# The batch loop of an attention core, written out on every engine

### What does this kernel compute?

```python
q, k, v = x @ w_q.T, x @ w_k.T, x @ w_v.T
mem_out = _retrieve(q, memories, memory_norms)
scores = jnp.einsum('bhqd,bhkd->bhqk', qh, kh) * hd ** (-0.5)
scores = jnp.where(causal, scores, jnp.float32(-1000000000.0))
local_out = jnp.einsum('bhqk,bhkd->bhqd', softmax(scores), vh)
attn = (g * mem_out + (1.0 - g) * local_out) @ w_o.T
...
x = x + 0.5 * ffn(layernorm(x))
x = x + attn(layernorm(x))
x = x + 0.5 * ffn(layernorm(x))
```

### What does the change do?

The loop instruction around the first three turns is replaced on each of the five engines by a loop of the generating program, so that every turn has instructions of its own. `b` is then a constant, and so are the semaphore values and the addresses made from it. The steps of a turn, their order, and the last turn are unchanged. At `G == 0` SyncE now leaves out a wait that was already met on the first pass.

```diff
@@ block.sync
-            with sp.Fori(0, B - 1) as b:
-                core_turn(b)
-            core_turn(B - 1, True)
+            for b in range(B):
+                core_turn(b, b == B - 1)
@@ block.gpsimd
-            with pool.Fori(0, B - 1) as b:
-                core_turn(b)
-            core_turn(B - 1, True)
+            for b in range(B):
+                core_turn(b, b == B - 1)
@@ ScalarE
-            with act.Fori(0, B - 1) as b:
-                core_turn(b)
-            core_turn(B - 1, True)
+            for b in range(B):
+                core_turn(b, b == B - 1)
@@ VectorE
-            with dve.Fori(0, B - 1) as b:
-                core_turn(b)
-            core_turn(B - 1, True)
+            for b in range(B):
+                core_turn(b, b == B - 1)
@@ TensorE
-            with pe.Fori(0, B - 1) as b:
-                core_turn(b)
-            core_turn(B - 1, True)
+            for b in range(B):
+                core_turn(b, b == B - 1)
```

### What did one profiled run look like?

One profiled execution on the slowest core, in us unless ns is written; L12 is line 12 of the kernel. 1 busy time (PEld: TensorE's weight loads), 2 busy tenths in 40 slices (PEclk: granted clock), 3 DMA queues, 4 the chain that ended last, 5 costly groups with the idle time before them and its releaser, 6 DMA issues.

```text
span 1362.7 us, 24829 instructions
## 1 busy us (share of the span) xinstructions
PE 1280.9 (94%) x8247; PEld 899.1 (66%) x8296; DVE 802.2 (59%) x1572; ACT 605.1 (44%) x938; POOL 382.4 (28%) x557
## 2 busy tenths in 40 slices
PE   6999999999999978999999989999998999999998
PEld 5878787787878756444444434444433888888887
DVE  5554564555555368788878878888872333333331
ACT  5354342525153330466656656666666233222222
POOL 2342332324131420222222222222222333223223
PEclk9999999998999989799999999999999999999999
DMA  8020201102020354944444554654000111110100
GB/s 279 1 68 19 70 28 51 62 17 78 1 77 5 93 121 64 126 72 72 72 72 81 87 83 69 84 91 76 10 10 24 40 31 31 31 31 15 31 15 16
DMA packets 90669, 78.44 MB, mean 58 GB/s; under 512 B 28348, under 2 KB 79548, under 8 KB 90300
## 3 DMA queue, kind: packets, MB, share of 16 engines
q1 hardware_dynamic: 90376, 77.08, 27.2%
q10 hardware_dynamic: 192, 0.02, 0.0%
HBM read 47.29 MB, written 29.38 MB: 56 GB/s over the span
## 4 chain that ended last, share of the span: by engine, by line
PE 76%; issue 9%; DVE 6%; ACT 3%; POOL 2%; DMA 2%; SPq 2%; POOLq 0%; DVEq 0%; ACTq 0%
PE big L510 22%; PE bank L534 14%; PE bank L1687 10%; PE bank L1653 9%; PE big L1672 9%; PE bank L510 6%; DVE part_mx L1356 2%; PE bank L491 2%; DMA v_groups<-va 2%; ACT PT L1115 1%; DVE X L1294 1%; PE bank L1650 1%; POOL gT_l L654 1%; SPq L747 1%; PE bank L1700 1%
## 5 line engine op out<-in xcount | busy, mean ns | idle before, releaser
L1356 DVE TENSOR_REDUCE part_mx<-bank 128x1 f32<-128x512 f32 (+2 forms) x576 | 365.3, 685 | 80.4 <-PE bank L1653 78.6
L1115 ACT ACTIVATE PT<-big 128x1024 f32<-128x1024 f32 (+3 forms) x384 | 298.8, 809 | 226.9 <-PE big L1672 224.0
L1653 PE MATMUL bank<-K,Q 96*128 96x128 bf16 (+2 forms) x1280 | 202.3, 268 | 12.9 <-DVE part_mx L1356 3.8
L582 ACT ACTIVATE silu<-big 128x512 f32<-128x512 f32 x128 | 76.7, 599 | 291.2 <-PE big L510 283.1
L940 POOL TENSOR_SCALAR_AFFINE_SELECT PT<-PT 128x256 f32<-128x256 f32 x256 | 103.6, 408 | 345.3 <-ACT PT L1115 342.7
L1672 PE MATMUL big<-Q,K 99*128 99x512 bf16 (+3 forms) x768 | 189.8, 331 | 10.3 <-issue 6.4
L1653 PEld LDWEIGHTS bank<-K,Q 96*128 96x128 bf16 x1280 | 101.1, 99 | 140.3 <-DVE part_mx L1356 80.8
L1687 PE MATMUL bank<-PT,Vg 128*32 128x512 f32 (+3 forms) x1536 | 165.1, 502 | 1.5 <-ACT PT L1115 1.3
L534 PE MATMUL bank<-wd_h,gT_h 128*128 128x256 f32 x512 | 152.5, 298 | 4.8 <-DVE rest L1227 2.9
L534 PE MATMUL bank<-wd_l,gT_h 128*128 128x256 f32 x512 | 148.7, 290 | 0.0
L534 PE MATMUL bank<-wd_h,gT_l 128*128 128x256 f32 x512 | 148.6, 290 | 0.0
(11 more groups left out here) (211 smaller groups left out, 2103.3 us busy)
## 6 DMA issues: line engine op xcount, KB each, us to landing
Q<-q_parts SPq DMA_DIRECT2D x192, 64.0 KB, 4.7
K<-k_parts SPq DMA_DIRECT2D x96, 128.0 KB, 5.2
v_groups<-va SPq DMA_DIRECT2D x32, 256.0 KB, 2.3
Vg<-v_groups SPq DMA_DIRECT2D x16, 512.0 KB, 7.8
X<-in_x SPq DMA_DIRECT2D x8, 512.0 KB, 9.5
o_groups<-Lg SPq DMA_DIRECT2D x16, 256.0 KB, 2.0
o_in<-o_groups SPq DMA_DIRECT2D x32, 128.0 KB, 2.4
out<-X SPq DMA_DIRECT2D x8, 512.0 KB, 2.9
```

The costliest lines, as they stand in the source:

```text
L582: act.activation(silu[:, j % 2, :], half(j % 2), ACT.Silu).then_inc(f.silu_done.sem, 1)
L1115: act.activation(PT[:, h0:h0 + 2, 0:w], st[:, :, 0:w], ACT.Exp, scale=SCALE).then_inc(p_done.sem, 1)
L1356: dve.tensor_reduce(part_mx[:, g % 2, col:col + (nh - 1) * CT + 1:CT, slot], s, AX.X, ALU.max).then_inc(ring_free.sem, 1)
L1653: last = pe.matmul(s[:, j * nk * P:(j + 1) * nk * P], Q[g][0:PARTS, qt // CT, h0 + j, qt % CT * P:(qt % CT + 1) * P], K[g][0:PARTS, h0 + j ...
```

### How fast was the old version?

| | |
|---|---|
| median time | 1361.15 us |
| profiled execution's own time | 1364.47 us |
| its span | 1362.7 us |
| granted clock of TensorE, mean | 0.977 |
| instructions | 24829 |
| TensorE (PE) busy | 1280.9 us, 94% |
| TensorE weight loads (PEld) busy | 899.1 us, 66% |
| VectorE (DVE) busy | 802.2 us, 59% |
| ScalarE (ACT) busy | 605.1 us, 44% |
| GpSimd (POOL) busy | 382.4 us, 28% |

### What was expected?

The prediction took TensorE to bound the attention core. From 1361.15 us it took 8.2 us, 7.2 us for two jumps back and 1 us for low clock and register work, giving about 1353 us, range 1348.5 to 1357.5 us.

### Did it help?

Run time went down by 0.85%.

With the turns written out the kernel took 1349.66 us (median of 6 runs, 1349.37 to 1350.57) against 1361.44 us (median of 6 runs, 1358.24 to 1363.81): a ratio of 0.9915, with a 95% interval of 0.9901 to 0.9929, 11.8 us faster.

What follows compares the result with a forecast made beforehand.

Steps and rivals of the forecast that it cites:

- 7.2 us for the jumps back: TensorE at the ends of turns 0 and 1: without the jump back, 3.71 + 3.50 = 7.2 us go.
- 1 us for the rest: On TensorE's path: an estimated 1 us for the rest of the low clock and register work on the way.
- a wait for another engine "that long": After TensorE's idle stretches at the jumps: the next work waits for nothing else as long, so the saving holds.
- only what delays TensorE counts: Attention core: TensorE is busy for nearly all of each turn and the other engines wait for it.
- The way to a slower kernel: Written-out turns fetched badly beside loads: two more 3.4 us stops per turn, 20 us, about 1373 us; slower by over 0.5%: 0.05.

### Why was the prediction right, and which term was too small?

**Forecast and outcome.** The prediction was 1353 us, in a range of 1348.5 to 1357.5 us: 7.2 us for the jumps back and 1 us for the rest, all on TensorE's own path. The 1349.66 us measured lie inside the range, 3.3 us below the forecast. The mechanism was right for TensorE's jump; the sum missed a slower VectorE, in two ways told below.

**The main cause.** The kernel became 11.8 us faster (1361.44 to 1349.66 us) chiefly because TensorE no longer jumps back over a turn of its program, and VectorE, whose own slow jump lay in the shadow of TensorE's, doesn't either. Each of TensorE's two jumps was one branch instruction of 3.8 and 3.3 us on the engine that bounds the core, and with what came behind it cost 4.28 and 3.82 us; these 8.1 us are most of the 11.0 us by which the attention core got shorter. With every engine but TensorE written out both stops stayed whole (14.66 and 15.01 us from the last output copy of a turn to the first of the next, against 10.63 us without a jump). With one jump in place of two, one stop was left, where the jump was.

**It is the far target, not the branch.** The prediction named the jump as the cause of an idle stretch that the profile only calls "issue". With a loop of one pass around each turn, whose branches on TensorE fall through in 74 to 93 ns, the core took the 474.6 us of the written-out kernel. TensorE's seven-pass loop in the next layer, 491 instructions long, jumps back in 207 to 240 ns with no instruction packet in 220 us; a turn has 2257 instructions. The Trainium skill ("Runtime: NRT & Kernel Launch", section Instruction fetch mechanics) warns of this: a taken branch to a target outside the current window of two blocks forces a fetch. The trace agrees: TensorE's queue brings one instruction packet during each of its stops, and VectorE's queue one during each of VectorE's. That the fetch is what fills the stop follows from these coincidences; no run changed the fetch alone.

**The size of the stop was right.** The prediction took the same steps of TensorE after a jump (6.91 and 6.70 us) and where turn 2 runs on into the last turn (3.20 us) and got 7.2 us for both. Measured to a later point, and against the kernel without jumps, the two cost 8.1 us. The 0.9 us between are the sum of three differences. First the clock: after each stop it was granted at its lower level of 1.2 GHz for 3.4 us (from 683.8 and from 810.1 us), and the end of this stretch lay behind the point to which the prediction measured. The eight products there took 1.47 and 1.22 us where they take 1.06 us at the full clock, 0.6 us in all. Neither stretch is there after the change. Second the base: in the 3.20 us TensorE still waits 1.14 us for VectorE's scaling, and after the change it waits 0.68 us and does the same steps in 2.94 us; that is 0.5 us for both jumps. Third, 0.2 us the other way, since the transposes start 0.08 us later after the last output copy than they did. In before, behind the first stop and where turn 2 runs on:

```profile
686.33 1.47 PE L1687 MATMUL bank<-PT,Vg 128*32 128x512 f32 x8
...
935.07 0.82 PE L1653 MATMUL bank<-K,Q 96*128 96x128 bf16 x6 [1.14 <-DVE Lg L1389]
```

**The term that was too small.** One microsecond was added for the rest of the low clock and for register work on the way. It should have been 3.8 us: the 0.9 us just told, 2.7 us inside the three turns, and 0.2 us at the loop's exit. The 2.7 us come from VectorE's program in the loop. With only TensorE written out a turn took 111.95 us, with all engines but TensorE 111.17 us, with none 112.08 us: so about 0.8 of the 0.9 us a turn belongs to the other four engines. With only TensorE and VectorE written out it is all gone (111.13 us).

Register work alone is not enough to explain it. With turn 0 written out and a loop over turns 1 and 2, the loop's turns on VectorE hold the same 380 instructions, and a turn lost only 0.2 us. Most of the 0.9 us sits at two places of a turn, where VectorE's next instruction comes 0.3 us late: at a reciprocal of the first group (already at the register instruction ahead of it) and at a reduction of the last. VectorE in the loop (before) at both, with the same reciprocal in the second group between them, and then written out (after):

```profile
588.56 0.22 DVE L1364 TENSOR_REDUCE rmx<-part_mx 128x16 f32<-128x64 f32 x1
589.02 0.26 DVE L1385 RECIPROCAL rden<-bank 128x16 f32<-128x16 f32 x1 [0.24 <-issue]
...
619.19 0.22 DVE L1364 TENSOR_REDUCE rmx<-part_mx 128x16 f32<-128x64 f32 x1
619.33 0.25 DVE L1385 RECIPROCAL rden<-bank 128x16 f32<-128x16 f32 x1
...
670.94 0.22 DVE L1364 TENSOR_REDUCE rmx<-part_mx 128x16 f32<-128x64 f32 x1
671.40 1.89 DVE L1356 TENSOR_REDUCE part_mx<-bank 128x4 f32<-128x512 f32 x3 [0.25 <-issue]
...
583.99 0.22 DVE L1361 TENSOR_REDUCE rmx<-part_mx 128x16 f32<-128x64 f32 x1
584.13 0.25 DVE L1382 RECIPROCAL rden<-bank 128x16 f32<-128x16 f32 x1
...
665.83 0.22 DVE L1361 TENSOR_REDUCE rmx<-part_mx 128x16 f32<-128x64 f32 x1
665.96 1.88 DVE L1353 TENSOR_REDUCE part_mx<-bank 128x4 f32<-128x512 f32 x3
```

The first reciprocal starts 0.46 us after the reduction in the loop and 0.14 us after it written out, and TensorE's wait for the scaling falls from 0.56 us to nothing there. In the other three groups of the same loop it follows after 0.14 us, with the same register instruction in between. Counted in the trace of before, the two late instructions are 256 apart, in each turn. That points to where the instructions lie in the program rather than to what they compute, but it is argued and not shown. The prediction had ruled out a wait for another engine "that long", which held, and put too little on many short ones.

**What hid behind the stop.** The prediction held that only what delays TensorE counts, and priced only TensorE's jump. VectorE jumps too, with 2.8 to 3.0 us to its next instruction. While TensorE stood still that cost next to nothing. With TensorE alone written out it came to light as 1.5 and 1.6 us between the turns, and the kernel took 1354.74 us. With VectorE written out as well it took 1349.28 us. ScalarE, GpSimd and SyncE resume within 0.35 us of their jumps and don't matter. A change on TensorE alone, costed from TensorE's stop, would have been overrated: the core won 5.4 us and not 8.1. That the forecast did not suffer from this was luck as far as the sum goes: the change happened to write out VectorE as well.

**The danger that did not come.** The way to a slower kernel was that the longer program would be fetched badly beside the loads, with more stops of 3.4 us. There is none: TensorE has no wait for "issue" from 552 to 935 us, and instruction packets fell from 101 to 91. The loop had fetched in each pass as well, and the written-out program executes fewer instructions (22499 against 24829), since the register work is gone.

**What stays open.** Why VectorE is 0.3 us late at two places of a turn in this loop, and not in the loop over turns 1 and 2 with the same instructions, was not tried; a fetch inside the turn is a rival to register work that no run settles. The medians moved by 0.6 to 2.1 us more than the cores of the single profiled executions. The low clock ahead of the core, whose recorded length differs by up to 6.8 us between executions, is large enough for that (at half the speed 3.4 us at most, an estimate), but it was not separated.

### What carries over to other kernels?

Look for idle time of the bounding engine put down to "issue" at the end of a long loop body, and look for a branch there: on TensorE its own duration shows the stop, on VectorE the branch lasted 63 ns and the stop came behind it. "Issue" alone does not prove a jump: ahead of the core all seven profiles have one such stretch of 3.2 or 3.3 us on TensorE with no branch near, and in before it ends just after ScalarE has written what TensorE reads next. A body that has to be fetched again costs this jump in every pass, while a short body costs nearly nothing. Price it at a place where the same steps run on without the jump, up to the point where the clock is whole again, and ask of every other engine whether it jumps at the same moment, because the shorter stop hides in the longer one and the engines have to be written out together. A loop on an engine that hands short pieces of work back and forth with the bounding one is worth a look as well: here it cost 0.9 us of a 112 us turn.

### What did the hardware show that was not expected?

- The jump back over 380 instructions on VectorE cost 2.8 to 3.0 us, nearly as much as that over 2257 on TensorE (3.3 to 3.9 us), while 262 on ScalarE cost 0.25 us.
- In the loop VectorE's next instruction came 0.3 us late twice a turn, at places 256 of its instructions apart.
- The written-out program fetched less than the loop: 55 and 36 instruction packets against 62 and 39.
- A stop of TensorE of 3.4 us was followed by 3.4 us at the lower clock level, from 683.8 us on after the stop that ended at 683.5 us.
